# Products of two widths issued in turn: a batched Gram triangle on one TensorE

## The chip, the cores and the metric

One core of a Trainium2 chip runs the kernel. The time is the device time of one execution in microseconds. Before the change it is 239.78 us, the median of three runs (239.63 to 240.53). The profiled execution, from which every row below comes, took 240.72 us.

## The reference

The input holds 2048 batches of 64 features with 128 numbers each, in fp32 (67 MB). For each batch the reference forms all products of two features and keeps those above the diagonal, row after row: 2016 numbers a batch.

```python
gram = jnp.einsum('bfd,bgd->bfg', x, x)      # x: (2048, 64, 128), fp32
out = gram[:, IU, JU]                        # IU, JU = np.triu_indices(64, k=1)
```

## The kernel before

**Sets, halves, lots, banks.** The batches are worked off in 16 sets of 128. A set has two halves, each half four lots of 16 batches (one lot for each group q of 32 partitions), and a lot is one load of 512 KB into `x_rows` (line 147). A lot holds eight tiles of 128 rows (two batches each). PE flips every tile against an identity, so that the 128 numbers of a feature lie along the partitions (line 197); four flips fill one bank of PSUM, so a set has 16 banks of flips, which go round in a ring of four (`flip_ps`). ACT copies three banks of four into `x_flipped` (line 236), DVE every fourth (line 265; banks 3, 7, 11 and 15).

**Products.** A half is 16 packs `p` of four batches, one batch for each group q of 32 output partitions. For a batch PE forms two products: a wide one, features 32 to 63 against features 0 to 62 (line 209), and a narrow one, features 0 to 31 against 0 to 30 (line 216). Each product shows as two matmuls in the trace, so a half has 128 wide and 128 narrow ones. `wide_ps` has two banks, eight packs each; `narrow_ps` has one. In `gram` a half's wide products all come first, one bank after the other, then its narrow ones. Each stretch of them waits until its bank has been copied out (`wide_moved`, `narrow_moved`), and each half until its flips have been copied (`flip_by_act`, `flip_by_dve`); these counts depend on the loop's register, as PE's loop over the sets is a real one.

**Behind the products.** DVE copies the wide banks into `columns` (`wide_out`, line 276), ACT the narrow ones (line 245). `columns` has the batch's number within its group along the free dimension; DVE's 32 by 32 transposes bring rows of the triangle back to one partition per batch. They are of three kinds: `corner_out` (line 298, two instructions, rows 32 to 62 into `corner`), `rows_out` (line 288 by way of `turn`, 15 pairs and a single at line 309, the narrow part of rows 0 to 30) and `squares` (16 pairs, the wide part of rows 0 to 31). Rows and squares are written one over the other's margin in `triangles`, so the squares come after the rows. POOL packs the corner's rows tightly into `triangles` (line 136, 31 copies a set). SP's queue stores the finished set, 1008 KB (line 150).

**Order.** The order on every engine is written out by hand. DVE does the transposes of set s − 1 between its copies of set s: in `body` they are dealt out between the copies of banks 3, 7, 11 and 15, and what is left comes before the wide copies. `columns`, `corner` and `triangles` exist twice, for even and odd sets; `stored`, `corner_packed` and `squares_done` say when one is free. SP loads lot l of the next set once lot l of this one is flipped (line 163), and behind the last lot's load of a set it waits for the squares and the packing of the set before and stores that (line 171). PE flips lot 0 of the next set at the end of its loop, behind the products. The last set's triangle goes out in three stores (lines 172 to 178), its corner packed by ACT (14 rows, `LONG`) and POOL together.

Of the kernel before, what the change touches and what calls it, by code (L numbers as in the profile page):

```python
# [5 lines left out]
def build_gram_triangle(nc, x, out):  # L6
# [4 lines left out]
    P = 128  # L11
# [32 lines left out]
    with ctx:  # L44
# [17 lines left out]
        narrow_ps = ps("narrow_ps", [P, LOT * HALF])  # L62
# [32 lines left out]
        def last(s):  # L95
            return isinstance(s, int) and s == SETS - 1

# [5 lines left out]
        WIDE_BANKS = 2  # L103
        SQUARES = HALF // 2

        LONG = HALF + 14
# [3 lines left out]
        def flips_of(n):  # L110

            l, i = n // BANKS, n % BANKS
            flips = slice(i * PER_BANK, (i + 1) * PER_BANK)
            rows = x_flipped[:, l // QUADS, l % QUADS].rearrange("d (p j) -> d p j", j=FLIPS)
            lot = flip_ps[:, :].rearrange("d (l j p) -> d l p j", j=FLIPS, p=P)[:, l % 2]
            return rows[:, :, flips], lot[:, :, flips]

# [26 lines left out]
        def _(sp):  # L144
# [29 lines left out]
            sp.wait_ge(squares_done, SETS * SQUARES)  # L174
            store(SETS - 1, row_start[HALF // 2], row_start[HALF])
            sp.wait_ge(corner_packed, SETS)
            sp.wait_ge(long_packed, 1)
            store(SETS - 1, row_start[HALF], TRI)
            for i in range(2):
                sp.wait_ge(stored[i], 16 * (SETS // 2 + (LAST_PARTS - 1 if i else 0)))  # L180

        @block.tensor
        def _(pe):
            def flip(s, lots):
                for l in lots:
                    pe.wait_ge(x_loaded[l], (s + 1) * 16)
                    for i in range(BANKS):
                        n = l * BANKS + i

                        if not (first(s) and n < RING):  # L190
                            if n % RING == RING - 1:
                                pe.wait_ge(flip_by_dve, s * DVE_BANKS + n // RING)
                            else:
                                pe.wait_ge(flip_by_act, s * ACT_BANKS + ((n // RING - 1) * (RING - 1) + n % RING + 1))
                        for j in range(i * PER_BANK, (i + 1) * PER_BANK):
                            at = (n % RING * PER_BANK + j % PER_BANK) * P
                            t = pe.transpose(flip_ps[:, at:at + P], x_rows[:, l, j, :], ident[:, :])  # L197
                        t.then_inc(flip_in_psum, 1)

            def gram(s, e):  # L200
                at = x_flipped[:, e].rearrange("d q (b f) -> d q b f", f=F)
                pe.wait_ge(flip_by_act, s * ACT_BANKS + (e + 1) * (ACT_BANKS // HALVES))
                pe.wait_ge(flip_by_dve, s * DVE_BANKS + (e + 1) * (DVE_BANKS // HALVES))
                for i in range(WIDE_BANKS):
                    pe.wait_ge(wide_moved, s * (HALVES * WIDE_BANKS) + (e * WIDE_BANKS + i + 1))
                    for p in range(i * LOT // WIDE_BANKS, (i + 1) * LOT // WIDE_BANKS):
                        for q in range(QUADS):
                            rows = at[:, q, p, :]
                            m = pe.matmul(wide_ps[q * HALF:(q + 1) * HALF, p * F:p * F + WIDE],  # L209
                                          rows[:, HALF:], rows[:, :WIDE], start=True, stop=True)  # L210
                    m.then_inc(wide_in_psum, 1)
                pe.wait_ge(narrow_moved, s * HALVES + (e + 1))
                for p in range(LOT):
                    for q in range(QUADS):
                        rows = at[:, q, p, :]
                        m = pe.matmul(narrow_ps[q * HALF:(q + 1) * HALF, p * HALF:p * HALF + NARROW],  # L216
                                      rows[:, :HALF], rows[:, :NARROW], start=True, stop=True)
                m.then_inc(narrow_in_psum, 1)
# [6 lines left out]
            flip(0, range(0, 1))  # L225
            with pe.Fori(0, SETS) as s:
                flip(s, range(1, LOTS))
                gram(s, 0)
                gram(s, 1)
                flip(s + 1, range(0, 1))  # L230

        @block.scalar
        def _(act):
# [4 lines left out]
            def narrow_out(s, parity, e):  # L238
# [5 lines left out]
                products = narrow_ps[:, :].rearrange("r (k c) -> r c k", c=HALF)[:, :NARROW, :]  # L244
# [17 lines left out]
        def _(dve):  # L262
# [4 lines left out]
            def wide_out(s, parity, e):  # L267
                if e == 0 and not (isinstance(s, int) and s < 2):

                    dve.wait_ge(squares_done, (s - 1) * SQUARES)  # L270
                for i in range(WIDE_BANKS):
                    dve.wait_ge(wide_in_psum, s * (HALVES * WIDE_BANKS) + (e * WIDE_BANKS + i + 1))
                    part = LOT // WIDE_BANKS
                    at = e * LOT + i * part
                    products = wide_ps[:, i * BANK:(i + 1) * BANK].rearrange("r (k c) -> r c k", c=F)[:, :WIDE, :]
                    dve.tensor_copy(columns[parity][:, NARROW:, at:at + part], products).then_inc(wide_moved, 1)  # L276
# [13 lines left out]
            def corner_out(s, parity):  # L290
                dve.wait_ge(wide_moved, (s + 1) * (HALVES * WIDE_BANKS) + 2)
                if not (isinstance(s, int) and s < 2):

                    dve.wait_ge(corner_packed, s - 1)
# [69 lines left out]
```

## Time and profile before

| | us |
|---|---|
| median of three runs | 239.78 |
| the profiled execution | 240.72 |
| its span, first to last instruction | 238.90 |
| PE busy (matmul) | 219.0 |
| PE's weight loads | 212.3 |
| DVE busy | 174.7 |
| ACT busy | 123.1 |
| POOL busy | 67.9 |

The span is what the profile shows; 1.82 us of the execution lie around it. In a group's row, L197 is line 197 of the kernel, `out<-in` names the tiles, `x64` counts instructions; "[3.82 <-issue]" is idle time of the engine before the row and what ended it. PEld is the loading of weights, which runs beside PE's matmuls. A line of the view in order of time gathers instructions of one kind that follow each other, from the first start to the last end; matmuls overlap, so such a line is longer than the distance of the starts.

### The profile page before, as it was taken

The page shows a single profiled execution, that of the slowest core. Times are in us where ns is not written, and L with a number is a line of the kernel's source. Part 1 is how long each engine was busy: PE and PEld are TensorE (multiplying, and loading weights), DVE is VectorE, ACT ScalarE, POOL GpSimd, SP SyncE. Part 2 cuts the span into 40 slices and gives each one's busy share as a digit, 9 for nine tenths or more (in the row PEclk, how much of TensorE's full clock was granted, in tenths as well). Part 3 has the DMA queues.
Part 4 walks back from the last instruction along what each step waited for, and adds up shares of the span by engine and source line. Part 5 has one row for each costly group of instructions (what it writes and reads, how often), then busy time and mean ns, then how long its engine had stood idle before and what let it go on. Part 6 is the DMA issues. An engine that isn't in the chain of part 4 may idle for free.

```text
span 238.9 us, 20824 instructions
## 1 busy us (share of the span) xinstructions
PE 219.0 (92%) x9224; PEld 212.3 (89%) x9224; DVE 174.7 (73%) x674; ACT 123.1 (52%) x239; POOL 67.9 (28%) x488
## 2 busy tenths in 40 slices
PE   2883699999999999999999999999999999999970
PEld 2673599999999999999999999999999999999960
DVE  0230278796969697896969696987969696978974
ACT  3540065564819284654729183645648192846540
POOL 1000070331507060422407070513315070704221
PEclk9997589999999999999999999999999999999997
DMA  6999038999999999999999999999999999999124
GB/s 226 400 414 361 11 126 350 413 346 390 394 412 395 398 395 402 396 396 399 361 397 393 413 387 409 377 402 409 361 419 366 396 401 402 384 402 376 74 108 173
DMA packets 21180, 83.83 MB, mean 351 GB/s; under 512 B 2352, under 2 KB 2608, under 8 KB 21168
## 3 DMA queue, kind: packets, MB, share of 16 engines
q1 hardware_dynamic: 21168, 83.70, 90.1%
q8 instruction: 4, 0.07, 0.1%
q14 instruction: 8, 0.07, 0.1%
HBM read 67.17 MB, written 16.52 MB: 350 GB/s over the span
## 4 chain that ended last, share of the span: by engine, by line
PE 87%; DMA 4%; issue 3%; DVE 3%; SPq 1%; ACT 0%; DVEq 0%
PE flip_ps L197 46%; PE wide_ps L209 27%; PE narrow_ps L216 15%; DMA x_rows<-x_dram 4%; DVE triangles L288 2%; SPq L147 1%; DVE corner L298 1%; DVE columns L276 0%; ACT x_flipped L236 0%; DVEq L44 0%; DVE triangles L309 0%
## 5 line engine op out<-in xcount | busy, mean ns | idle before, releaser
L197 PE MATMUL flip_ps<-ident,x_rows 128*128 128x128 f32 x1032 | 119.1, 276 | 5.8 <-DMA x_rows<-x_dram 5.2
L197 PEld LDWEIGHTS flip_ps<-ident,x_rows 128*128 128x128 f32 x1032 | 113.7, 141 | 7.8 <-issue 5.4
L136 POOL COPY triangles<-corner 128x10 f32<-128x10 f32 (+30 forms) x482 | 67.2, 200 | 165.1 <-DVE corner L298 165.1
L236 ACT ACTIVATE x_flipped<-flip_ps 128x512 f32<-128x512 f32 x192 | 101.4, 599 | 14.8 <-PE flip_ps L197 14.7
L288 DVE STREAM_TRANSPOSE triangles<-columns 128x64 f32<-128x64 f32 x496 | 72.4, 209 | 1.7 <-ACT columns L245 1.1
L276 DVE COPY columns<-wide_ps 128x504 f32<-128x504 f32 x64 | 43.7, 683 | 40.7 <-PE wide_ps L209 39.2
L245 ACT ACTIVATE columns<-narrow_ps 128x496 f32<-128x496 f32 x32 | 18.7, 585 | 94.2 <-PE narrow_ps L216 94.2
L209 PE MATMUL wide_ps<-x_flipped 128*32 128x63 f32 x4096 | 65.0, 222 | 2.2 <-issue 1.6
L209 PEld LDWEIGHTS wide_ps<-x_flipped 128*32 128x32 f32 x4096 | 60.0, 112 | 6.4 <-ACT x_flipped L236 2.5
L265 DVE COPY x_flipped<-flip_ps 128x512 f32<-128x512 f32 x64 | 43.9, 686 | 15.9 <-PE flip_ps L197 13.6
L216 PE MATMUL narrow_ps<-x_flipped 128*32 128x31 f32 x4096 | 43.7, 199 | 4.4 <-issue 4.4
L216 PEld LDWEIGHTS narrow_ps<-x_flipped 128*32 128x32 f32 x4096 | 41.6, 111 | 4.7 <-issue 4.7
L298 DVE STREAM_TRANSPOSE corner<-columns 128x512 f32<-128x512 f32 (+1 forms) x32 | 20.3, 673 | 1.7
L309 DVE STREAM_TRANSPOSE triangles<-columns 128x32 f32<-128x32 f32 x16 | 2.7, 169 | 0.0
L258 ACT ACTIVATE triangles<-corner 128x31 f32<-128x31 f32 (+13 forms) x14 | 1.7, 208 | 0.3 <-DVE corner L298 0.3
L236 ACT ACT_TABLE_LOAD x1 | 1.3, 1283 | 0.7 <-PEq L358 0.7
L343 DVE MEMSET triangles<- 128x32 f32 x1 | 0.1, 85 | 0.8 <-PEq L358 0.8
L126 POOL TENSOR_SCALAR_AFFINE_SELECT ident<-ident 128x128 f32<-128x128 f32 x1 | 0.3, 294 | 0.2 <-POOL ident L124 0.2
L124 POOL MEMSET ident<- 128x128 f32 x1 | 0.2, 205 | 0.3 <-POOLq L358 0.3
L358 POOL MEMSET const-float32-0.0<- 128x1 f32 x1 | 0.1, 99 | 0.2 <-issue 0.2
L358 POOL MEMSET const-bfloat16-1.0<- 128x1 bf16 x1 | 0.1, 102 | 0.0
L358 POOL MEMSET const-uint8-127<- 128x1 uint8 x1 | 0.1, 102 | 0.0
(2 smaller groups left out, 0.2 us busy)
## 6 DMA issues: line engine op xcount, KB each, us to landing
x_rows<-x_dram SPq DMA_DIRECT2D x128, 512.0 KB, 7.1
out_dram<-triangles SPq DMA_DIRECT2D x15, 1008.0 KB, 10.1
out_dram<-triangles SPq DMA_DIRECT2D x1, 444.0 KB, 2.5
out_dram<-triangles SPq DMA_DIRECT2D x1, 316.0 KB, 2.3
out_dram<-triangles SPq DMA_DIRECT2D x1, 248.0 KB, 2.5
x_rows<-x_dram SPq DMA_DIRECT2D x1, 64.0 KB, 4.2
```

Of the source, the lines that this page charges most:

```text
L136: m = pool.tensor_copy(*packed(parity, c))
L147: sp.dma_start(x_rows[:, n % LOTS], x_lots[s, e, q]).then_inc(x_loaded[n % LOTS], 16)
L197: t = pe.transpose(flip_ps[:, at:at + P], x_rows[:, l, j, :], ident[:, :])
L209: m = pe.matmul(wide_ps[q * HALF:(q + 1) * HALF, p * F:p * F + WIDE], rows[:, HALF:], rows[:, :WIDE], start=True, stop=True)
L216: m = pe.matmul(narrow_ps[q * HALF:(q + 1) * HALF, p * HALF:p * HALF + NARROW], rows[:, :HALF], rows[:, :NARROW], start=True, stop=True)
L236: act.activation(*flips_of(n), ACT.Copy).then_inc(flip_by_act, 1)
L245: act.activation(to, products, ACT.Copy).then_inc(narrow_moved, 1)
L265: dve.tensor_copy(*flips_of(n)).then_inc(flip_by_dve, 1)
L276: dve.tensor_copy(columns[parity][:, NARROW:, at:at + part], products).then_inc(wide_moved, 1)
L288: return dve.transpose(to, rows)
L298: t = dve.transpose(corner[parity][:, a:b, :], cols[:, a:b, :])
L309: dve.transpose(triangles[parity][:, place(n, False):place(n, False) + HALF], columns[parity][:, n, :]).then_inc(rows_turned, 1)
```

## The change

PE issues the products of a pack together: four wide ones and then the four narrow ones of the same batches, pack after pack. `narrow_ps` gets a bank for each half. Of the waits between products two are left in a set, ahead of the second half and in the middle of it, and three more stand ahead of the last lot's flips; PE's waits for ACT's last banks and for the next set's lot 0 are taken over by DVE, ahead of the two wide copies that PE waits for. The flips of the next set's lot 0 have no waits of their own. DVE turns the rows first, the two corner instructions come behind the copies of banks 3 and 7, rows and squares fill the other gaps, and the four wide copies stand apart with the last four squares between the first two. DVE waits for the store of the triangle ahead of the rows, no longer ahead of the corner. At the end SP stores the corner rows before the second part of the squares, and ACT packs 17 rows of the last corner.

```diff
-        narrow_ps = ps("narrow_ps", [P, LOT * HALF])
+        narrow_ps = ps("narrow_ps", [P, HALVES, LOT * HALF])
...
+        PART = LOT // WIDE_BANKS
-        LONG = HALF + 14
+        LONG = HALF + 17
...
+        def wide_of(parity, e, i):
+            at = e * LOT + i * PART
+            products = wide_ps[:, i * BANK:(i + 1) * BANK]
+            return (columns[parity][:, NARROW:, at:at + PART],
+                    products.rearrange("r (k c) -> r c k", c=F)[:, :WIDE, :])
...
-            sp.wait_ge(squares_done, SETS * SQUARES)
-            store(SETS - 1, row_start[HALF // 2], row_start[HALF])
             sp.wait_ge(corner_packed, SETS)
             sp.wait_ge(long_packed, 1)
             store(SETS - 1, row_start[HALF], TRI)
+            sp.wait_ge(squares_done, SETS * SQUARES)
+            store(SETS - 1, row_start[HALF // 2], row_start[HALF])
...
-            def flip(s, lots):
...
+            def lot_ready(s, l):
+                pe.wait_ge(x_loaded[l], (s + 1) * 16)
+            def bank_free(s, n):
+                if first(s) and n < RING:
+                    return
+                if n % RING == RING - 1:
+                    pe.wait_ge(flip_by_dve, s * DVE_BANKS + n // RING)
+                else:
+                    pe.wait_ge(flip_by_act, s * ACT_BANKS + ((n // RING - 1) * (RING - 1) + n % RING + 1))
+            def flip(s, n):
+                for j in range(n % BANKS * PER_BANK, (n % BANKS + 1) * PER_BANK):
+                    at = (n % RING * PER_BANK + j % PER_BANK) * P
+                    t = pe.transpose(flip_ps[:, at:at + P], x_rows[:, n // BANKS, j, :], ident[:, :])
+                t.then_inc(flip_in_psum, 1)
+            def flip_lots(s, lots):
                 for l in lots:
...
-            def gram(s, e):
...
+                    lot_ready(s, l)
+                    for n in range(l * BANKS, (l + 1) * BANKS):
+                        bank_free(s, n)
+                        flip(s, n)
+            def rows_of(e):
+                return x_flipped[:, e].rearrange("d q (b f) -> d q b f", f=F)
+            def products(e, packs):
+                for p in packs:
                     for q in range(QUADS):
+                        rows = rows_of(e)[:, q, p, :]
+                        m = pe.matmul(wide_ps[q * HALF:(q + 1) * HALF, p * F:p * F + WIDE],
+                                      rows[:, HALF:], rows[:, :WIDE], start=True, stop=True)
+                    if p % PART == PART - 1:
+                        m.then_inc(wide_in_psum, 1)
+                    for q in range(QUADS):
+                        rows = rows_of(e)[:, q, p, :]
+                        m = pe.matmul(narrow_ps[q * HALF:(q + 1) * HALF, e, p * HALF:p * HALF + NARROW],
                                       rows[:, :HALF], rows[:, :NARROW], start=True, stop=True)
-                m.then_inc(narrow_in_psum, 1)
+                if packs.stop == LOT:
+                    m.then_inc(narrow_in_psum, 1)
+            def first_half_ready(s):
+                pe.wait_ge(flip_by_act, s * ACT_BANKS + ACT_BANKS // HALVES)
+                pe.wait_ge(flip_by_dve, s * DVE_BANKS + DVE_BANKS // HALVES)
+                pe.wait_ge(wide_moved, s * (HALVES * WIDE_BANKS) + 1)
+            def second_half_ready(s):
+                pe.wait_ge(wide_moved, s * (HALVES * WIDE_BANKS) + 2)
+            def second_bank_free(s):
+                pe.wait_ge(wide_moved, s * (HALVES * WIDE_BANKS) + 3)
...
-            flip(0, range(0, 1))
+            flip_lots(0, range(0, 1))
             with pe.Fori(0, SETS) as s:
-                flip(s, range(1, LOTS))
-                gram(s, 0)
-                gram(s, 1)
-                flip(s + 1, range(0, 1))
+                flip_lots(s, range(1, LOTS - 1))
+                first_half_ready(s)
+                flip_lots(s, range(LOTS - 1, LOTS))
+                products(0, range(0, LOT))
+                second_half_ready(s)
+                products(1, range(0, PART))
+                second_bank_free(s)
+                products(1, range(PART, LOT))
+                for n in range(BANKS):
+                    flip(s + 1, n)
...
-                products = narrow_ps[:, :].rearrange("r (k c) -> r c k", c=HALF)[:, :NARROW, :]
+                products = narrow_ps[:, e].rearrange("r (k c) -> r c k", c=HALF)[:, :NARROW, :]
...
-            def wide_out(s, parity, e):
-                if e == 0 and not (isinstance(s, int) and s < 2):
-                    dve.wait_ge(squares_done, (s - 1) * SQUARES)
-                for i in range(WIDE_BANKS):
-                    dve.wait_ge(wide_in_psum, s * (HALVES * WIDE_BANKS) + (e * WIDE_BANKS + i + 1))
...
+            def wide_out(s, parity, e, i):
+                if e == 0 and i == 0:
+                    if not (isinstance(s, int) and s < 2):
+                        dve.wait_ge(squares_done, (s - 1) * SQUARES)
+                    dve.wait_ge(flip_by_act, (s + 1) * ACT_BANKS)
+                if e == 0 and i == 1:
+                    dve.wait_ge(x_loaded[0], (s + 2) * 16)
+                dve.wait_ge(wide_in_psum, s * (HALVES * WIDE_BANKS) + (e * WIDE_BANKS + i + 1))
+                dve.tensor_copy(*wide_of(parity, e, i)).then_inc(wide_moved, 1)
...
-            def corner_out(s, parity):
-                dve.wait_ge(wide_moved, (s + 1) * (HALVES * WIDE_BANKS) + 2)
-                if not (isinstance(s, int) and s < 2):
-                    dve.wait_ge(corner_packed, s - 1)
-                    dve.wait_ge(stored[parity], (s - parity) * (16 // 2))
+            def corner_out(s, parity, part):
                 cols = columns[parity][:, NARROW + HALF:, :]
-                for a, b in ((0, HALF // 2), (HALF // 2, HALF - 1)):
-                    t = dve.transpose(corner[parity][:, a:b, :], cols[:, a:b, :])
-                t.then_inc(corner_turned, 1)
+                if part == 0:
+                    dve.wait_ge(wide_moved, (s + 1) * (HALVES * WIDE_BANKS) + 1)
+                    if not (isinstance(s, int) and s < 2):
+                        dve.wait_ge(corner_packed, s - 1)
+                    dve.transpose(corner[parity][:, :HALF // 2, :], cols[:, :HALF // 2, :])
+                else:
+                    dve.transpose(corner[parity][:, HALF // 2:, :], cols[:, HALF // 2:, :]).then_inc(corner_turned, 1)
...
                     if n == 0:
                         dve.wait_ge(narrow_moved, (s + 1) * HALVES + 1)
+                        if not (isinstance(s, int) and s < 2):
+                            dve.wait_ge(stored[parity], (s - parity) * (16 // 2))
...
-                    corner_out(s - 1, 1 - parity)
-                    rows_out(s - 1, 1 - parity, range(0, 6))
+                    rows_out(s - 1, 1 - parity, range(0, 7))
                 flip_out(s, 3)
                 if before:
-                    rows_out(s - 1, 1 - parity, range(6, 14))
+                    corner_out(s - 1, 1 - parity, 0)
+                    rows_out(s - 1, 1 - parity, range(7, 10))
                 flip_out(s, 7)
                 if before:
-                    rows_out(s - 1, 1 - parity, range(14, 16))
-                    squares(s - 1, 1 - parity, range(0, 6))
+                    corner_out(s - 1, 1 - parity, 1)
+                    rows_out(s - 1, 1 - parity, range(10, 13))
                 flip_out(s, 11)
                 if before:
-                    squares(s - 1, 1 - parity, range(6, 14))
+                    rows_out(s - 1, 1 - parity, range(13, 16))
+                    squares(s - 1, 1 - parity, range(0, 5))
                 flip_out(s, 15)
                 if before:
-                    squares(s - 1, 1 - parity, range(14, 16))
-                wide_out(s, parity, 0)
-                wide_out(s, parity, 1)
-            dve.memset(triangles[0][:, :PAD], 0.0).then_inc(wide_moved, WIDE_BANKS)
+                    squares(s - 1, 1 - parity, range(5, 12))
+                wide_out(s, parity, 0, 0)
+                if before:
+                    squares(s - 1, 1 - parity, range(12, 16))
+                wide_out(s, parity, 0, 1)
+                wide_out(s, parity, 1, 0)
+                wide_out(s, parity, 1, 1)
...
-            corner_out(SETS - 1, 1)
+            corner_out(SETS - 1, 1, 0)
+            corner_out(SETS - 1, 1, 1)
```

## Rows read from the trace of the kernel before

**Rows 1.** The page: busy time by engine; group of the flips (mean ns).

```profile
PE 219.0 (92%) x9224; PEld 212.3 (89%) x9224; DVE 174.7 (73%) x674; ACT 123.1 (52%) x239; POOL 67.9 (28%) x488
...
L197 PE MATMUL flip_ps<-ident,x_rows 128*128 128x128 f32 x1032 | 119.1, 276 | 5.8 <-DMA x_rows<-x_dram 5.2
```

**Rows 2.** The chain that ended last, two pieces eight sets apart (start, us).

```profile
110.93 7.14 PE flip_ps L197 x64
...
217.11 7.14 PE flip_ps L197 x64
```

**Rows 3.** PE in order of time, one set (start, us to the last end).

```profile
97.59 7.20 PE L197 MATMUL flip_ps<-ident,x_rows 128*128 128x128 f32 x64
104.72 1.97 PE L209 MATMUL wide_ps<-x_flipped 128*32 128x63 f32 x128
106.51 1.30 PE L216 MATMUL narrow_ps<-x_flipped 128*32 128x31 f32 x128
107.85 1.97 PE L209 MATMUL wide_ps<-x_flipped 128*32 128x63 f32 x128
109.61 1.32 PE L216 MATMUL narrow_ps<-x_flipped 128*32 128x31 f32 x128
```

**Rows 4.** Views by tile: one matmul's ns, min/median/max; first and last start.

```profile
L209 PE MATMUL wide_ps<-x_flipped x256: 215/218/243, 104.7 to 109.6; 128*32 128x63 f32 x128
...
L216 PE MATMUL narrow_ps<-x_flipped x24: 192/195/195, 106.5 to 106.7; 128*32 128x31 f32 x24
```

**Rows 5.** PE in order of time, stretches 106.50:106.69 and 106.9:107.5.

```profile
106.51 0.37 PE L216 MATMUL narrow_ps<-x_flipped 128*32 128x31 f32 x24
...
106.71 0.99 PE L216 MATMUL narrow_ps<-x_flipped 128*32 128x31 f32 x91
```

**Rows 6.** All engines in order of time, 100:132, lines of DVE and POOL.

```profile
100.20 1.12 DVE L288 STREAM_TRANSPOSE triangles<-columns 128x64 f32<-128x64 f32 x8
...
101.34 0.69 DVE L265 COPY x_flipped<-flip_ps 128x512 f32<-128x512 f32 x1
...
104.83 0.69 DVE L265 COPY x_flipped<-flip_ps 128x512 f32<-128x512 f32 x1
105.44 0.36 DVE L288 STREAM_TRANSPOSE triangles<-columns 128x64 f32<-128x64 f32 x2
...
109.88 0.68 DVE L276 COPY columns<-wide_ps 128x504 f32<-128x504 f32 x1 [0.20 <-PE wide_ps L209]
110.69 1.27 DVE L298 STREAM_TRANSPOSE corner<-columns 128x512 f32<-128x512 f32 x2
...
112.02 4.32 POOL L136 COPY triangles<-corner 128x31 f32<-128x31 f32 x31 [8.95 <-DVE corner L298]
```

**Rows 7.** Stretches: length, busy times; the last three: granted clock, DMA share, GB/s.

```profile
8.00:19.00 11.00, 1.00 1.03 415
84.38:97.65 13.27, 1.00 1.01 399
110.93:124.20 13.27, 1.00 0.99 384
...
20.80:31.10 10.30, 7.25 (x362) 6.88 (x362) 2.64 (x4) 0.58 (x1) 0.25 (x2) 0.50 0.26 103
```

**Rows 8.** The page's DMA issues: count, KB each, median us to landing.

```profile
x_rows<-x_dram SPq DMA_DIRECT2D x128, 512.0 KB, 7.1
out_dram<-triangles SPq DMA_DIRECT2D x15, 1008.0 KB, 10.1
```

**Rows 9.** Line 147, loads issued in 98:105.5 and in 111.5:118.5.

```profile
DMA to landing us min/median/max: 4.9/6.3/7.9
...
DMA to landing us min/median/max: 6.1/7.5/9.4
```

**Rows 10.** In order of time: PE in 15:31.5, and SP's queue in 223.9:239.

```profile
21.58 1.70 PE L216 MATMUL narrow_ps<-x_flipped 128*32 128x31 f32 x106 [3.82 <-issue]
...
225.29 11.06 SPq L150 DMA_DIRECT2D out_dram<-triangles  x4
```

More of the change, by code:

```diff
@@ L93, in first @@
             return isinstance(s, int) and s == 0
-        def last(s):
-            return isinstance(s, int) and s == SETS - 1
         BEYOND = 1
@@ L183, in _ @@
         def _(pe):
-            def flip(s, lots):
-                for l in lots:
[L186 to L198, printed above, removed]
@@ L200, in gram @@
-            def gram(s, e):
-                at = x_flipped[:, e].rearrange("d q (b f) -> d q b f", f=F)
-                pe.wait_ge(flip_by_act, s * ACT_BANKS + (e + 1) * (ACT_BANKS // HALVES))
-                pe.wait_ge(flip_by_dve, s * DVE_BANKS + (e + 1) * (DVE_BANKS // HALVES))
-                for i in range(WIDE_BANKS):
[L205 to L213, printed above, removed]
-                    for q in range(QUADS):
-                        rows = at[:, q, p, :]
-                        m = pe.matmul(narrow_ps[q * HALF:(q + 1) * HALF, p * HALF:p * HALF + NARROW],
-                                      rows[:, :HALF], rows[:, :NARROW], start=True, stop=True)
-                m.then_inc(narrow_in_psum, 1)
@@ L265, in flip_out @@
                 dve.tensor_copy(*flips_of(n)).then_inc(flip_by_dve, 1)
-            def wide_out(s, parity, e):
-                if e == 0 and not (isinstance(s, int) and s < 2):
-                    dve.wait_ge(squares_done, (s - 1) * SQUARES)
-                for i in range(WIDE_BANKS):
-                    dve.wait_ge(wide_in_psum, s * (HALVES * WIDE_BANKS) + (e * WIDE_BANKS + i + 1))
[L273 to L276, printed above, removed]
+            def wide_out(s, parity, e, i):
[7 more added lines that the diff above has]
+                dve.tensor_copy(*wide_of(parity, e, i)).then_inc(wide_moved, 1)
             def place(c, of_wide):
```

1 line of the change is left out of this document (added).

## The prediction

> **What bounds the kernel now.** First the page's busy times: PE is busy 219.0 of 238.9 us, far ahead of DVE, ACT and POOL [rows 1]. A busy PE is not yet a PE at its peak, so next the chain that ended last: from 31 us on it runs through PE's flips and products, and a set repeats every (217.11 − 110.93)/8 = 13.27 us [rows 2]. The granted clock in these sets is 1.00, the 2.4 GHz level [rows 7]. Third, PE's instructions of one set in order of time [rows 3]. Matmuls overlap, so I count from start to start: a row's length less that of one matmul (0.218 us wide, 0.195 us narrow [rows 4], 0.276 us a flip [rows 1]) is the distance from its first start to its last.
>
> - 64 flips: 7.20 − 0.28 = 6.92 us, 0.110 us each.
> - Last flip (97.59 + 6.92 = 104.51) to first wide: 0.21 us, 0.10 more than a step of the flips.
> - 128 wide: 1.97 − 0.22 = 1.75 us, 13.8 ns each, 55.1 ns for a round of four.
> - 128 narrow: 1.30 − 0.20 = 1.10 us, 8.7 ns each on average, but at two speeds [rows 5]. The first 24 start within 0.37 − 0.195 = 0.175 us, 30.4 ns for four; the later 91 within 0.99 − 0.197 = 0.79 us, 35 ns for four. I read it so: the slow wide products leave a store of ready instructions; the narrow ones use it up and then go at the pace at which instructions reach PE.
> - Last narrow of the first half (106.51 + 1.10 = 107.61) to first wide of the second: 0.24 us. Only the three waits between the halves stand there, behind an empty store.
> - Last narrow of the second half (109.61 + 1.12 = 110.73) to the next flip (97.59 + 13.27 = 110.86): 0.13 us.
>
> So PE is the bound, and part of its set is lost to instruction supply. The fourth view, the stretches with their DMA share, shows a second engine close behind: a set moves 8 × 512 KB in and 1008 KB out, 5.23 MB [rows 8], and in the sets the DMA share is 0.99 to 1.01 at 384 to 399 GB/s [rows 7].
>
> **The change, part by part.**
>
> *Wide and narrow in turn.* A pack of four batches is 8 wide and 8 narrow matmuls, two rounds of each. Where supply does not bind, that is 2 × 55.1 + 2 × 30.4 = 171 ns. Supply at the later narrow rate, 35 ns for four, needs 140 ns for 16; so PE draws instructions more slowly than they come, the narrow ones run at their first speed, and the store refills during the wide ones. 32 packs: 5.47 us. Before, from first wide to next flip was 110.86 − 104.72 = 6.14 us; after it is 5.47 + 0.13 = 5.60. Saved 0.54 us a set. From one side: nothing is gained on the narrow rate and the gap between halves alone goes, 0.23 us. From the other, the 0.10 us at the step from flips to wide goes too (no wait stands there any more): 0.64 us. I take 0.54: the 24 narrow ones right behind wide ones are the nearest row to a pack, and the 0.10 I keep, since nothing that PE waits for there is late: the half that it reads was copied long before.
>
> On that edge the Trainium skill (TensorEngine Tiling (Array Packing), Key Properties) says that a change of tiling mode drains the engine and a change of tile does not. By it the 0.10 us stays, wide and narrow share one mode, and the sum is the same 0.54; the trace agrees as far as it goes, since from wide to narrow there is no gap (the last wide at 104.72 + 1.75 = 106.47, the first narrow at 106.51).
>
> *Three waits of PE.* The first group now stands ahead of the last lot's flips and is hidden by eight flips of 0.11 us. Of the two in the products each is one register operation and a wait. The wait for the narrow bank stood inside a half in the same way, and there the first narrow starts 0.04 us after the last wide [rows 3]: cost 0, since 31 ns a pack of spare supply refill the store. If that cover is gone, each costs at most the 0.24 us seen between halves, 0.48 a set.
>
> *Whether DVE is in time for them.* I count from the first wide, t = 0 at 104.72 [rows 3, 6]. DVE's copy of the last bank starts at 0.11 and its next operation 0.61 later, at 0.72. Eight turns and the start of the next copy take 1.14 us, so seven squares take 1.01: the first wide copy runs from 1.73 to 2.41. PE asks for it at 16 × 0.171 = 2.74: 0.3 to spare. Four squares (0.61 + 0.63) bring DVE to 2.97; the last wide of that half has started at about 2.68, and a copy follows it by 0.28 (109.88 less 107.85 + 1.75), so this copy ends at 3.65, and PE asks at 4.10. In the flips each gap between copies holds at most eight turns or their like (a corner half of 0.64 and three turns: 0.61 + 0.64 + 0.48 = 1.73 of the 1.75 for four banks). DVE's cost is 0. Behind its new waits, for ACT's last bank and for the next set's lot 0, stand only its own wide copies.
>
> *Moved steps.* The corner is turned about 3.9 us later, so POOL's 4.3 us of packing, which ended 5.5 us after the first flip, end 9.4 after it, 2.2 us into the products; the squares end at 2.97 there, so the store waits for the squares as before and is issued some 1.9 us later in the set. In SP's queue the next load behind it waits for flips nearly 4 us later. ACT gets a second narrow bank and waits for nothing new. Cost 0.
>
> *Start and end.* In set 0 PE stands 3.82 us without instructions [rows 10], and behind that the clock is at 0.50, 1.2 GHz [rows 7]; the same instructions must come, so the stop stays, and only the products behind it gain, about 0.3 us (bounds −1 and +1). At the end DVE's last wide copy comes 0.23 us after PE's last product, 5.70 us into the products instead of 109.88 − 104.72 = 5.16, since a wide one is now among the last: 0.54 lost. Of the last stores the one for the squares now goes last; before, one more issue (of four in 225.29 to 236.35 [rows 10], some 0.4 us) stood behind it. Together −0.1.
>
> Sum for PE alone: 14 sets from the second's products to the last's, 14 × 0.54 = 7.6, + 0.3 − 0.1 = 7.8 us. The profiled execution took 240.72 us (span 238.90 and 1.82 around it), 0.94 over the median 239.78; I take the 7.8 off the median: 232.0.
>
> *What is late next: the loads.* With a set of 13.27 − 0.54 = 12.73 us the DMA must move 411 GB/s. The stretch with loads alone and a full queue shows 415, whole sets 384 to 399 [rows 7]. So the DMA's own set lies between 5.23 MB/415 = 12.6 us and 13.27. I take 13.1, by the best rate of a whole set with a store in it. Then loads fall back 0.37 us a set. Their lead: lot 7 is issued when its flips end, 104.8, and flipped a set later, from about 117.1 on, 12.3 us after; the longest landing of a set is 7.9 to 9.4 us [rows 9], so about 3.5 us of lead. 14 × 0.37 = 5.2, less 3.5, is 1.7 us of waits for loads in the last five sets. The bounds are 0 and 14 × 0.54 − 3.5 = 4.1 us. Result: 232.0 + 1.7 = 233.7.
>
> The Trainium skill (DMA: Bandwidth & Descriptors, Where 436 GB/s comes from) holds the memory side of one core to about 358 GB/s, under the 435 of its ports. By 358 an estimate for a set is 14.6 us, and there would be nothing to win on PE. The sets run at 384 to 399 here, so the measurement decides against 358; the limit by ports lies above what I use.
>
> **Rivals.**
> - *PE's pace throughout.* Loads keep up because their slower stretches come from the way they are asked for now. For it: 415 GB/s with a full queue. Against: no set with a store was over 399. 232.0; with the 0.10 at the flips gone as well, 14 × 0.10 less, 230.6.
> - *The DMA is the bound already*, its set 13.27 whatever PE does. For it: a share of 1.0. Against: no wait of PE for a load in these sets. Only the lead is won: 232.0 + 4.1 = 236.1.
> - *The waits in the products are not covered*, or DVE is late for them by as much: 0.1 to 0.48 us a set, 14 times that is 1.4 to 6.7 us, 233 to 239. Against: the wait inside a half cost nothing before.
> - *Slower: PE pauses where a narrow round is followed by a wide one.* This order occurs in the old trace only across the 0.24 us gap. If it cost what the step from flips to wide costs, 0.10 us, 31 of them a set are 3.1 us, 15 sets × (3.1 − 0.54) = 38 us: 278. It decides from 0.54/31 = 17 ns each. Against: wide to narrow is free, and both use the same 32 columns of weights.
> - *The change doesn't do what it says*: narrow products stay at 35 ns a round though they stand among wide ones; then only the gap goes, 14 × 0.23 = 3.2: 236.6.
>
> **How the numbers follow.** Forecast 233.7, own range 232 to 235.5: 0.45. PE's pace: 0.26. DMA bound already: 0.07. Waits: 0.08. Narrow rate stays: 0.05. Pause, slower: 0.06; 0.03 for what I don't see. I place the prediction at 233.5, a little toward PE's pace. The range 230.0 to 237.0 leaves out the pause, the worse half of the waits and the tails. A measurement here can tell 0.5%, 1.2 us, from no change: faster 0.88 (all cases under 238.6), same 0.04, slower 0.08.
>
> **What would show it.** In the changed trace: from a set's first wide to the next flip 5.6 us, flips still 7.1 up to the first wide; no idle PE in mid-products, else the wait for the wide copies is the next bound; a period of 12.7 us at first, then 13.1 when flips wait for loads; landings that lengthen by 0.4 us a set. A period of 12.7 to the last set with landings that stand still makes my DMA term wrong; a period over 13 from the start makes the PE term wrong.

## The result and the profile after

The changed kernel took 234.2 us (median of four runs, 233.99 to 234.61); the kernel before, beside it, 239.7 us (four runs). The ratio is 0.9769, with a 95% interval of 0.9739 to 0.9798. The profiled execution took 234.61 us with a span of 232.8 us, 6.1 us less than the span before. The forecast was 233.5 us. It came out 0.7 us away, but several of its terms missed: the PE term was too large, the DMA term should have been zero, and the tail lost more than was counted. These errors cancel, and that was luck.

First the chain that ended last, the answer to [rows 2] (start, us, what). Two pieces lie eight sets apart:

```profile
107.77 7.14 PE flip_ps L203 x64
...
210.38 7.14 PE flip_ps L203 x64
```

A set now repeats every (210.38 − 107.77)/8 = 12.83 us instead of 13.27. The flips' piece is as long as before, so the 0.44 us come from the products alone. PE in order of time, the answer to [rows 3], at the start of one set's products (start, length, engine, line):

```profile
114.83 0.32 PE L221 MATMUL wide_ps<-x_flipped 128*32 128x63 f32 x8
114.97 0.24 PE L227 MATMUL narrow_ps<-x_flipped 128*32 128x31 f32 x8
115.03 0.30 PE L221 MATMUL wide_ps<-x_flipped 128*32 128x63 f32 x8
115.14 0.24 PE L227 MATMUL narrow_ps<-x_flipped 128*32 128x31 f32 x8
115.20 0.30 PE L221 MATMUL wide_ps<-x_flipped 128*32 128x63 f32 x8
```

The wide groups start at 115.03 and 115.20, one pack apart, and no idle time stands at any of them. From the single starts in the trace, one pack of this set takes 173.3 ns: the first wide round 58.3, the second 55.0, and the two narrow ones 28.3 and 31.7. Second, the waits of the whole run (engine, line, what it waited for: us in total, times, longest):

```profile
DVE columns L313 <- PE wide_ps L221: 33.3, 35, 6.3
...
PEld wide_ps L221 <- issue: 9.8, 19, 4.5
...
PE flip_ps L203 <- DMA x_rows<-x_dram: 4.5, 2, 4.4
```

DVE waits for PE's wide products, and no row shows PE waiting for DVE's copies. PE's 4.5 us for loads are two waits, of which one took 4.4: they lie in the first set. From the second set on no flip waits for a load. Third, the stretches of whole sets, as in [rows 7], and the landings of the loads issued in two of them, as in [rows 9] (for the stretches: length, busy times of PE, PEld, DVE, ACT and POOL, clock, DMA share, GB/s):

```profile
63.60:76.40 12.80, 12.80 (x580) 12.59 (x583) 10.86 (x44) 7.39 (x15) 4.27 (x32) 1.00 1.02 416
114.90:127.70 12.80, 12.80 (x581) 12.59 (x582) 10.86 (x44) 7.39 (x15) 4.27 (x32) 1.00 1.02 405
153.40:166.20 12.80, 12.80 (x580) 12.59 (x584) 10.86 (x43) 7.39 (x15) 4.27 (x32) 1.00 1.01 406
```

```profile
DMA to landing us min/median/max: 6.1/7.7/9.4
...
DMA to landing us min/median/max: 6.3/7.7/9.5
```

PE is busy from end to end of a set. 5.23 MB in 12.83 us are 408 GB/s on average (the sets' stretches show 399 to 416), at the share at which the sets of before moved 378 to 405, and the longest landing stands at 9.4 to 9.5 us (loads issued in 102 to 115 and in 191.8 to 204.6 us). The landings do not lengthen.

### The profile page after: what moved, and what is told of

It is laid out like the page before. It is cut to its first block, busy times and chain, and to the rows that moved or that the text cites. A ratio compares the mean times of both kernels' runs of the same rounds, so it can differ in the third digit from the quotient of the medians.

```text
span 232.8 us, 20757 instructions
## 1 busy us (share of the span) xinstructions
PE 212.5 (91%) x9224; PEld 207.4 (89%) x9224; DVE 174.4 (75%) x674; ACT 122.6 (53%) x242; POOL 67.0 (29%) x485
## 4 chain that ended last, share of the span: by engine, by line
PE 89%; issue 3%; DMA 3%; DVE 2%; ACT 1%; SPq 0%; DVEq 0%
PE flip_ps L203 49%; PE wide_ps L221 27%; PE narrow_ps L227 14%; DMA x_rows<-x_dram 3%; DVE triangles L325 2%; ACT x_flipped L271 1%; SPq L151 0%; DVE columns L313 0%; DVE corner L336 0%; DVEq L44 0%; DVE triangles L349 0%; DVE corner L334 0%
## 5 line engine op out<-in xcount | busy, mean ns | idle before, releaser
L140 POOL COPY triangles<-corner 128x7 f32<-128x7 f32 (+30 forms) x479 | 66.3, 198 | 159.4 <-DVE corner L336 159.4
L221 PE MATMUL wide_ps<-x_flipped 128*32 128x63 f32 x4096 | 93.9, 223 | 6.6 <-issue 6.6
L221 PEld LDWEIGHTS wide_ps<-x_flipped 128*32 128x32 f32 x4096 | 88.5, 114 | 9.8 <-issue 9.8
L227 PE MATMUL narrow_ps<-x_flipped 128*32 128x31 f32 x4096 | 92.5, 195 | 0.0
L227 PEld LDWEIGHTS narrow_ps<-x_flipped 128*32 128x32 f32 x4096 | 91.2, 112 | 0.0
L325 DVE STREAM_TRANSPOSE triangles<-columns 128x64 f32<-128x64 f32 x496 | 73.8, 209 | 2.2
L313 DVE COPY columns<-wide_ps 128x504 f32<-128x504 f32 x64 | 43.7, 683 | 34.8 <-PE wide_ps L221 33.3
L300 DVE COPY x_flipped<-flip_ps 128x512 f32<-128x512 f32 x64 | 43.9, 685 | 17.1 <-PE flip_ps L203 13.5
L334 DVE STREAM_TRANSPOSE corner<-columns 128x512 f32<-128x512 f32 x16 | 11.2, 701 | 0.0
L336 DVE STREAM_TRANSPOSE corner<-columns 128x480 f32<-128x480 f32 x16 | 10.7, 666 | 0.0
L293 ACT ACTIVATE triangles<-corner 128x31 f32<-128x31 f32 (+16 forms) x17 | 2.0, 207 | 1.3 <-DVE corner L336 1.3
```

The source lines that it names most:

```text
L140: m = pool.tensor_copy(*packed(parity, c))
L227: m = pe.matmul(narrow_ps[q * HALF:(q + 1) * HALF, e, p * HALF:p * HALF + NARROW], rows[:, :HALF], rows[:, :NARROW], start=True, stop=True)
L300: dve.tensor_copy(*flips_of(n)).then_inc(flip_by_dve, 1)
L313: dve.tensor_copy(*wide_of(parity, e, i)).then_inc(wide_moved, 1)
L325: return dve.transpose(to, rows)
L334: dve.transpose(corner[parity][:, :HALF // 2, :], cols[:, :HALF // 2, :])
```

## The experiments

Six kernels, before and after among them, take the change apart. The new waits of PE come with the second narrow bank and the new end of the last set. The table puts the six together; "products" is the time from a set's first product to its last and "flips" that from first flip to last, both in sets in the middle of the run. The two edges between them, 0.13 and 0.20 us, are the same in all six.

| waits of PE | products | DVE | products, us | flips, us | time, us |
|---|---|---|---|---|---|
| old | apart (before) | corner first | 6.01 | 6.93 | 239.8 |
| old | in turn (e1) | corner first | 5.76 | 7.42 | 244.4 |
| new | apart (e5) | corner first | 5.75 | 6.94 | 236.2 |
| new | apart (e2) | rows first | 5.75 | 6.93 | 235.8 |
| new | in turn (e3) | corner first | 5.57 | 7.32 | 239.9 |
| new | in turn (after) | rows first | 5.57 | 6.93 | 234.2 |

### e1: products in turn alone

The old kernel with wide and narrow products in turn and the second bank for the narrow ones. DVE's order stays, and so do PE's waits; only the one for a narrow bank now stands at the head of each half.

```diff
+pe.wait_ge(narrow_moved, s * HALVES + 1)
 ...
 for p in ...:
     for q in range(QUADS):
-        m = pe.matmul(wide_ps[...]...)
-    m.then_inc(wide_in_psum, 1)
-pe.wait_ge(narrow_moved, ...)
-for p in range(LOT):
+        w = pe.matmul(wide_ps[...]...)
+    if p % (LOT // WIDE_BANKS) == LOT // WIDE_BANKS - 1:
+        w.then_inc(wide_in_psum, 1)
     for q in range(QUADS):
-        m = pe.matmul(narrow_ps[q ...]...)
+        m = pe.matmul(narrow_ps[q ..., e, ...]...)
```

> The old kernel with one part of the change: wide and narrow products in turn and a second narrow bank, with the old waits between the halves and DVE's old order. My theory (DVE's new order is what lets PE keep the gain): the last wide copy now starts 0.23 us after the last product instead of 0.98 us before the next flip, so the corner and six pairs of rows push the copy of bank 3 some 1.0 us past its flips, PE waits about 0.6 us in the flips and again at the first products, and a set takes 13.2 to 13.5 us: 239 to 243 us in all, no gain or a loss. Rival theory (the order of DVE does not matter, the gain is the issue in turn): about 12.85 us a set, 234 to 235 us.

Measured: 244.37 us, ratio 1.0201 [1.0165, 1.0238], slower than before and above the 239 to 243 us expected. The products gained 0.25 us a set, and the flips lost 0.49. Its waits (same columns as above):

```profile
PEld flip_ps L197 <- DVE x_flipped L265: 7.3, 15, 0.5
```

Fifteen times, once a set, PE stands in the flips for a bank that DVE has not copied out. Of the products' gain nothing is left. After, where the corner stands behind the banks of flips, has no such wait.

### e2: the new waits and orders, products apart

After, with a half's wide products ahead of its narrow ones again.

```diff
-    products(0, range(0, LOT))
+    wides(0, range(0, LOT))
+    narrows(0)
```

> The changed kernel with wide and narrow products apart again: in each half all wide ones, then all narrow ones; new waits, two narrow banks and DVE's new order stay. My theory (narrow ones alone run short of instructions, and the waits cost the 0.23 us between halves): a half is again 1.77 + 1.1 us and only the gap between halves goes, a set takes about 13.05 us, 14 x 0.22 = 3 us over the changed kernel: 237 us. Rival (issue in turn gives nothing by itself, the waits give all): 234 to 234.5 us, within 0.3 us of the changed kernel.

Measured: 235.84 us, ratio 0.9837 [0.9817, 0.9856], between the two expectations. Its chain (start, us, what) shows what is won:

```profile
101.91 1.90 PE wide_ps L220 x128
103.80 1.09 PE narrow_ps L229 x76
104.89 1.78 PE wide_ps L220 x127
106.67 1.11 PE narrow_ps L229 x78
```

The second half's wide products follow the first half's narrow ones with no step between; of the old 0.24 us gap nothing is left. The products take 5.750 instead of 6.008 us: the moved waits are worth 0.26 us a set, and issuing in turn on top of them only 0.185 (5.750 to 5.565).

### e3: DVE turns the corner first, as before

After, with DVE's old order in `body`.

```diff
-    rows_out(s - 1, 1 - parity, range(0, 7))
+    corner_out(s - 1, 1 - parity, 0)
+    corner_out(s - 1, 1 - parity, 1)
+    rows_out(s - 1, 1 - parity, range(0, 6))
...
```

> The changed kernel with DVE's old order between the copies (both corner instructions first, then rows and squares as before); products in turn and the new waits stay. My theory: the copy of bank 3 is 0.9 to 1.0 us late, PE waits about 0.6 us for it, the first products then wait for DVE as well: 13.2 to 13.5 us a set, 240 to 243 us. Rival (DVE has slack enough in either order): 234 to 235 us.

Measured: 239.94 us, ratio 1.0006 [0.9989, 1.0024]: the whole gain is gone.

```profile
PEld flip_ps L203 <- DVE x_flipped L300: 6.1, 15, 0.4
```

The products are as fast as in after (5.566 us); the flips wait as in e1, 0.39 us a set.

### e5: the new waits alone

e2 with DVE's old order: products apart, corner first, PE's waits as in after.

> The changed kernel's new waits alone: products apart as in the old one, DVE's old order, two narrow banks. Theory (DVE's new order is only needed where products go in turn, since apart the last wide copy comes about 1 us before the next flips): no wait for DVE in the flips, a set as with products apart and the new order, 12.99 to 13.05 us, 235.5 to 237 us. Rival (DVE's new order has a worth of its own with the shorter set): flips stretched by 0.3 us or more, 240 us.

Measured: 236.16 us, ratio 0.985 [0.9816, 0.9883], within the expectation. No wait for DVE's copies of flips stands in its profile. So DVE's new order is wanted only where the products are issued in turn, and in turn pays only with it: the pair gives 2.0 us (236.16 to 234.2), the moved waits with the second narrow bank 3.6 (239.8 to 236.16).

### e7: flips in the middle of the products

After, with the next set's first eight flips moved from behind the products into the second half, eight packs ahead of its end.

```diff
     second_bank_free(s)
-    products(1, range(PART, LOT))
     ...            # flips of the next set's lot 0
+    products(1, range(PART, LOT))
```

> The changed kernel with the eight flips of the next set's lot 0 moved from behind the products to the middle of the second half, so that a set goes from products to flips and back once more. My theory (each change between flips and products costs PE a pause: 0.10 us on the way to wide ones, about 0.15 us on the way to flips): 0.2 to 0.3 us a set more, 3 to 5 us: 237 to 239 us. Rival (the late first step of flips and of products comes from the loop's end and its register operations, not from the change of operation): within 0.5 us of the changed kernel, 234 to 234.7 us.

Measured: 246.86 us, ratio 1.0295 [1.0261, 1.0329], slower by far more than any of the expectations. PE in order of time around the moved flips, and two pieces of the chain behind them:

```profile
110.06 0.25 PE L227 MATMUL narrow_ps<-x_flipped 128*32 128x31 f32 x8
110.24 1.09 PE L203 MATMUL flip_ps<-ident,x_rows 128*128 128x128 f32 x8
111.26 0.32 PE L221 MATMUL wide_ps<-x_flipped 128*32 128x63 f32 x8
```

```profile
112.86 0.26 issue
113.11 6.54 PE flip_ps L203 x56
```

The eight flips cost 0.13 us on entering and 0.20 on leaving, as at the ends of the products. On leaving, neither a wait nor the end of the loop stands there; on entering, a wait for a wide bank does (`second_bank_free`), but in after none does and the step is the same 0.13. So these edges belong to the change of operation, and that is what the prediction kept. A set takes 13.64 us, 0.81 more than in after, and the moved edges are 0.22 of it. The rest was not expected. The end of the loop now stands right behind the products, with the waits for the next lot, and the engine idles 0.26 us there: from the last product to the next flip it is 0.45 us instead of 0.13. Of the flips behind it four start 0.15 to 0.16 us after the one before instead of 0.11. In after, the eight flips stand ahead of the loop's end and cover both. How much of this the loop's branch costs and how much the waits' register operations is not shown.

### e4: the DMA's own set

After, with the narrow products of 7 of the 16 packs of each half left out, so that PE asks for loads sooner than they come.

```diff
-                    for q in range(QUADS):          # narrow products
+                    for q in range(QUADS if p % 2 or p == 0 else 0):
```

> The changed kernel with the narrow products of seven packs of 16 in each half left out (those output values are not the reference's), to bring PE's own set to about 12.0 us and see the DMA's. Theory (my prediction's term: the DMA's own set is about 13.1 us): already refuted at 12.83. Now: the floor is 5.23 MB at the 415 GB/s of the full queue, 12.6 us, so landings lengthen by 0.5 us a set, and after some six sets PE's flips wait for loads at 12.6 to 12.7 us a set: 230 to 232 us. Rival (the slow packets come with every set): the period stays at 12.8 in the later sets, 233.5 us. Second rival (the DMA has room still): 12.0 to 12.2 us to the end, 224 to 226 us.

Measured: 232.25 us, ratio 0.9678 [0.9654, 0.9702], from two runs. Stretches of its sets (columns as above), then landings of loads issued in 54 to 61, 78 to 85 and 120 to 134 us:

```profile
60.50:72.44 11.94, 11.94 (x466) 11.73 (x465) 10.69 (x43) 7.42 (x15) 4.33 (x33) 1.00 1.03 415
...
149.63:162.86 13.23, 12.57 (x465) 11.79 (x464) 10.81 (x42) 7.51 (x15) 4.29 (x32) 1.00 1.03 417
```

```profile
DMA to landing us min/median/max: 7.0/8.4/9.8
...
DMA to landing us min/median/max: 8.4/9.8/11.2
...
DMA to landing us min/median/max: 10.1/11.7/12.1
```

While PE needs 11.94 us a set, the longest landing grows by 0.7 us a set (9.8 to 11.2 in two). The last landings of lot 7 lie 12.62 us apart there: that is the DMA's own set. The time between such a landing and its first flip falls by 0.67 us a set until, at 96 us, it is used up and PE waits. The next set takes 12.8 us, and from 109 us on a set takes 13.1 to 13.5, which no expectation had. The trace has sixteen landings for each load, as many as the core has DMA engines; they are read here as one for each. From 109 to 188 us fifteen of them come round every 12.5 to 12.7 us, and one falls back by some 0.72 us a set, from 2.0 to 7.0 us behind the first of its load by 186 us. PE waits for the last. e6, below, shows the same, from about the same time. What holds that one engine no row tells. In after the last landing of a load stays within 3.1 us of the first. The Trainium skill (DMA: Bandwidth & Descriptors, Latency and other measured facts) says that two of the sixteen engines, 7 and 15, are usually slower than the others in traces, and its best guess at a cause belongs to descriptors written by software. Here the profile books the loads to a hardware queue (q1, hardware_dynamic), so that guess does not explain this case; one slow engine of sixteen is seen, and the records do not say which.

### e6: products of 31 columns only

After, with the wide products taken against features 0 to 30 only, 31 columns instead of 63; the products of features 32 to 63 with features 31 to 62 are left out.

```diff
-                        rows[:, HALF:], rows[:, :WIDE], ...
+                        rows[:, HALF:], rows[:, :NARROW], ...
```

> The changed kernel with wide products of 31 columns instead of 63 (the other 32 columns are not computed), so that all 512 product matmuls of a set are short. Theory (short matmuls run short of instructions): after the store is used up a round of four takes 33 ns, a pack of 16 about 133 ns in the second half of each stretch. Rival (short matmuls apart are held by the array itself and by what follows what): 30.4 ns a round, 122 ns a pack throughout. The time of the whole run is set by DVE's copies and by the loads then, some 228 to 232 us in either case; the pack in the trace decides.

Measured: 236.5 us, ratio 0.9856 [0.9775, 0.9936], from two runs, above the 228 to 232 us expected. PE at the start of one set's products:

```profile
38.84 0.27 PE L221 MATMUL wide_ps<-x_flipped 128*32 128x31 f32 x8
38.92 0.25 PE L227 MATMUL narrow_ps<-x_flipped 128*32 128x31 f32 x8
38.99 0.25 PE L221 MATMUL wide_ps<-x_flipped 128*32 128x31 f32 x8
39.05 0.25 PE L227 MATMUL narrow_ps<-x_flipped 128*32 128x31 f32 x8
39.12 0.26 PE L221 MATMUL wide_ps<-x_flipped 128*32 128x31 f32 x6
39.18 0.21 PE L227 MATMUL narrow_ps<-x_flipped 128*32 128x31 f32 x1
39.19 0.20 PE L221 MATMUL wide_ps<-x_flipped 128*32 128x31 f32 x1
```

By the single starts in the trace, behind the first round seven rounds of four start 31 to 32 ns apart; then two take 42 and 48, and from there on four matmuls take 33.3 ns to the end of the bank. The old narrow stretch does the same: six rounds at 29 to 32 ns, four of 43 to 50, then 33.3. So PE has a fast start and then a steady, slower pace, and the 33.3 ns of the theory hold against the 30.4 of the rival. That the start is a store of ready instructions and the pace that of their supply, as the prediction read [rows 5], fits these starts, but no row names it. What it read as one later pace of 35 ns is 33.3 ns and one break of about 50 ns where the fast start ends. The time of this run says little on PE, since from the sixth set on the loads bind (periods of 13 to 14 us).

### e8, e9, e10: the last stores

After, with the last set's corner stored first and the squares' rows in three stores, of which the last has 142 KB instead of 316 KB. (The expectation of e10 gives other sizes, wrongly.) e9 is after itself, beside e10.

```diff
-    sp.wait_ge(squares_done, (SETS - 1) * SQUARES + SQUARES // 2)
-    store(SETS - 1, 0, row_start[HALF // 2])
     sp.wait_ge(corner_packed, SETS)
     ...
-    sp.wait_ge(squares_done, SETS * SQUARES)
-    store(SETS - 1, row_start[HALF // 2], row_start[HALF])
+    for a, b in ((0, 16), (16, 24), (24, 32)):
+        sp.wait_ge(squares_done, (SETS - 1) * SQUARES + b // 2)
+        store(SETS - 1, row_start[a], row_start[b])
```

> The changed kernel with the last set's stores in another order: the corner rows first, since they are packed 1.1 us before half the squares are turned, and the squares' rows then in three parts instead of two. Theory (the last stores queue behind each other: 444, 248 and 316 KB are issued within 1.0 us and the last lands 2.97 us after its issue, where a store alone took 2.3 to 2.5): the last part is 150 KB and lands about 2.0 us after its issue, 0.7 to 1.1 us won: 233.1 to 233.6 us. Rival (a landing is mostly fixed time): under 0.4 us won, 233.9 to 234.3 us.

> The changed kernel itself, beside the version with split last stores on the same chip. Products in turn, period 12.83 us: 234.2 us, 0.976 to 0.977 of the kernel before. In the profile the last store is issued at the end of the squares and lands some 3.0 us later.

> The same kernel with the last set's corner stored first and its squares' rows in three stores, of which the last has 248 KB instead of 444 KB. If the first measurement of it holds, 233.6 to 233.8 us, 0.4 to 0.6 us under the changed kernel on the same chip. Rival: the difference came from two batches on different chips, and both give 234.2 us.

Measured: e8 233.67 us, ratio 0.9741 [0.9721, 0.976]; e9 234.28, 0.976 [0.9736, 0.9784]; e10 234.06, 0.9756 [0.9733, 0.978]. The DMA issues of e9, then of e10 (count, KB, us to landing):

```profile
out_dram<-triangles SPq DMA_DIRECT2D x1, 316.0 KB, 3.0
```

```profile
out_dram<-triangles SPq DMA_DIRECT2D x1, 142.0 KB, 2.4
```

From the squares' end to the last landing it is 2.99 us in the profiles of after and e9, and 2.46 and 2.44 in those of e8 and e10. So the profiles show half a microsecond at the end, twice, between what the theory (0.7 to 1.1) and the rival (under 0.4) had. The times of e9 and e10 differ by 0.2 us with ranges that overlap (233.89 to 235.14 and 233.21 to 234.45), so that the version beats the changed kernel is not settled by them.

## Where the prediction was right and where it failed

**PE's gain a set: the mechanism held, the size was off.** Forecast 0.54 us, measured 0.44 to 0.45: over 14 sets 6.26 us, not 7.6. The pack was to take 171 ns; it takes 173.3. The term that was mis-sized is the first wide round behind a narrow one: 58.3 ns, not 55.1; the narrow rounds, at 60.0 ns a pair, were a little better than the 60.8 forecast. Over 32 packs that is 0.07 us a set, most of what is missing. The "slower" rival asked for a pause there and decided from 17 ns; here are 3. Whether even these are a pause is open: the narrow round behind a wide one is as much shorter (28.3 ns, the next one 31.7), so that the pack takes what two wide rounds of 55.0 and two narrow ones of 31.7 would. In the old trace no wide round followed a narrow one closely, so no row could have shown the 58.3; but its early narrow rounds, one of 29 and then 31 to 32 ns, held the 31.7 that the average of 30.4 hid.

**How the gain divides.** The prediction split it into 0.23 us for the gap between the halves and 0.31 for issue in turn. The runs with products apart give 0.26 for the moved waits; issue in turn adds 0.185 behind them, and 0.25 if the old waits stay. The 32 wide rounds behind narrow ones, 3.3 ns longer each, are 0.11 us of the shortfall. If the old waits stay, the step over the gap between the halves also shrinks: from the start of the last narrow round to the first wide product it is 0.21 us in e1, 0.27 before.

**The step from flips to wide, 0.10 us, was rightly kept.** It measures the same in every variant, and e7 shows it away from any wait and from the loop's end. The Trainium skill (TensorEngine Tiling (Array Packing), Key Properties) has the engine drain at a change of tiling mode; e7 is in line with that, with 0.13 us into the flips and 0.20 out of them, where a step within the flips is 0.11.

**The waits and DVE.** PE's moved waits cost nothing, as forecast. DVE's first wide copy starts 1.67 us into the products (forecast 1.73) and DVE waits for PE, not PE for it. What the new order is worth was not priced ahead: e3 loses 0.39 us a set without it, nearly all that issue in turn and the waits had gained.

**The loads: the step that failed.** The prediction took 13.1 us for the DMA's own set, "by the best rate of a whole set with a store in it", 399 GB/s. That was no ceiling, and it was not even the best: its argument that "no set with a store was over 399" fails on a set of the old kernel itself (columns as above):

```profile
124.20:137.47 13.27, 13.23 (x577) 12.94 (x578) 10.90 (x43) 7.47 (x14) 4.33 (x31) 1.00 1.02 405
```

PE set the pace of those sets, and the DMA share of 1.0 did not say that the queue was full: after moves 408 GB/s on average at shares of 1.01 and 1.02. With PE out of the way (e4) a set takes 12.62 us, under the 12.83 that PE needs. That holds for the first 96 us of e4; in its second half, with one engine behind the others, a set takes 13.1 to 13.5, near the figure of the prediction. In after the loads never came to that, and what brings it on is open. The lead was read well enough: the last landing of lot 7 came 2.8 to 4.3 us ahead of its first flip in the steady sets of before, where 3.5 were counted. In after it falls from 2.4 to 2.8 us in the early sets to 1.9 in the last one, 0.05 a set and not 0.37. So the DMA term is zero instead of 1.7 us. Of the rivals, "PE's pace throughout" is the one that happened, with a smaller gain than its 232.0 us supposed.

On the 358 GB/s of the Trainium skill (DMA: Bandwidth & Descriptors, Where 436 GB/s comes from) the verdict of the prediction stands: the sets of after run at 399 to 416.

**Start and end.** PE's stop in set 0 stayed (4.35 us, before 3.82), and the second set's products began 0.47 us earlier than before instead of 0.3. That gain is not the change's alone: in e9, the same kernel, they began at 38.41 us, 0.07 later than before (38.34). At the end 0.1 us was to be lost; it was 0.6. These are the answering rows in order of time (before: 229.33 0.68 for the last wide copy, in a set whose products began at 224.18):

```profile
223.20 0.68 DVE L313 COPY columns<-wide_ps 128x504 f32<-128x504 f32 x1 [0.70 <-PE wide_ps L221]
...
227.22 2.14 DVE L325 STREAM_TRANSPOSE triangles<-columns 128x64 f32<-128x64 f32 x16
```

The last wide copy came 5.75 us into the products that begin at 217.45, before 5.15: 0.60 lost where 0.54 was counted. The squares end at 229.36, and the last store is issued at once, as foreseen. But it is the one of 316 KB, which lands in 3.0 us; before, it landed in 2.3 and one of 248 KB, in 2.5, came last. What the order of the stores won, the longer landing took: from the squares' end to the last landing it is 2.99 us, as before (2.98). The prediction counted the issue and not the landing.

**The sum.** In the profiled spans: 14 × 0.447 = 6.26 from the sets, 0.47 from the start, less 0.6 at the end, 6.1 us. The prediction has 7.6 + 0.3 − 0.1 − 1.7 = 6.1 for the same span. The equal sum is chance: the PE term was 1.3 us too high and the tail 0.5, and a DMA term that did not occur took that off. By the medians the change is worth 5.5 us, since the profiled execution of before lay 0.9 us over its median and that of after 0.4; hence 234.2 instead of 233.7. The profile of e9, with its later start, is 5.6 us shorter than that of before.

## What to carry to other kernels

A DMA share of 1.0 in the profile is no proof that the transfers are at their limit; what is moved per set at another engine's pace is a floor of the rate and no ceiling, and one run with less work on that engine shows more (here two figures, 12.62 us a set at first and over 13 later). Mixing slow and fast instructions avoids the slow pace of short ones among themselves, but measure first what is lost to waits at stage ends: here moving the waits gave 3.6 us, and mixing, with DVE's order, 2.0. An engine that works behind the products may need another order of its own before the mixing pays: issue in turn without DVE's new order lost 4.5 us (e1), and the new order without issue in turn changed nothing that can be told (e2 against e5).

## What the hardware showed that was not expected

- A matmul round with 63 columns behind one with 31 takes 58.3 ns, behind another with 63 columns 55.0; a round with 31 behind one with 63 takes 28.3, the next one 31.7.
- The step from products to flips (0.13 us) and back (0.20 us) occurs wherever the operation changes (e7).
- An end of the loop right behind the short products shows 0.26 us of idle time on PE (e7); with eight flips ahead of it, none is seen.
- Where loads bind, one of a load's sixteen landings (read as one DMA engine) falls 0.72 us a set behind the rest in the second half of the run, and a set takes 13.1 us or more, longer than the 12.83 of the kernel that does not wait for loads (e4, e6). A PE that is faster still would thus win little here: in e4 its set is 0.89 us shorter, and the time only 2.0 us.
